# The second expert layer of an audio tower: features on partitions instead of tokens on partitions

## The edit

The second layer is turned: `w2` is the stationary operand, 64 features of two experts stand on the 128 partitions (two column groups of TensorE), and the 188 tokens of a sequence are in the free dimension. A unit is half of a sequence's experts (four, as two pairs), 8 units in all. The gates are transposed (`turn_weights`), multiplied out to 64 partitions for each expert by a matrix of ones (`spread_weights`), copied by ScalarE to `G`, multiplied by VectorE to `GY`, and `third` sums over the experts with `GY` as the stationary operand and two stacked identities (`fold_sb`), and brings the tokens back on partitions; `b2` is one more product with the turned gates. `finish` adds the residual. All of these products are fp32. The choice of the top two takes 11 steps instead of 16, three of them on 8 x 8 comparisons per token. POOL's additions, `weight_half`, `copy_tokens`, `total` and `bias_rows` are gone. The first layer's outputs rotate through three banks instead of four. Output DMAs wait for a whole sequence.

```diff
-        layer1 = (MC, s1[:, 0:512], s2[:, 1536:2048], s2[:, 512:1024])
-        layer2 = (s1[:, 512:1024], s2[:, 0:512], MB)
+        layer1 = (MC, s1[:, 0:512], s2[:, 1536:2048])
+        layer2 = (s1[:, 512:1024], s2[:, 0:512])
+        spread_at = s2[:, 512:1024]
...
+            def weights_turned(c):
+                act.wait_ge(wT_ready, c + 1)
+                nc.scalar.activation(wT[:, b0:b0 + count_b, :]..., MB[0:E, 0:count_b * LQ], ACT.Copy).then_inc(wT_out, 1)
+            def weights_spread(n):
+                act.wait_ge(g_ready, n + 1)
+                passed(act, y_read, 2 * (b - 1))
+                nc.scalar.activation(G[:, b % 2, 2 * v:2 * v + 2, :], spread_at[:, 0:2 * LQ]..., ACT.Copy).then_inc(g_out, 1)
...
+                if i == 1:
+                    nc.vector.tensor_tensor(above[:, t, :, :], over_rows(lg[:, t, :]), over_j(lg[:, t, :]), ALU.subtract)
+                elif i == 2:
+                    nc.vector.tensor_tensor(above[:, t, :, :], above[:, t, :, :], earlier..., ALU.is_gt)
+                elif i == 3:
+                    nc.vector.tensor_reduce(count[:, t, :]..., above[:, t, :, :], AX.X, ALU.add)
...
+            def weight(n):
+                b, v = n // 2, n % 2
+                dve.wait_ge(y_ready, n + 1)
+                dve.wait_ge(g_out, n + 1)
+                nc.vector.tensor_tensor(GY[:, b % 2, 2 * v:2 * v + 2, :], layer2[v][:, 0:2 * LQ]...,
+                                        G[:, b % 2, 2 * v:2 * v + 2, :], ALU.mult).then_inc(y_read, 1)
+            def finish(b):
+                dve.wait_ge(f_ready, b + 1)
+                nc.vector.tensor_tensor(yo[:, b, :, :]..., MB[0:HALF, 0:2 * C], hsel[:, b, :, :]..., ALU.add).then_inc(y_out, 1)
...
-                passed(pe, gelu_done, n - 3)
+                passed(pe, gelu_done, n - 2)
...
-                    mm(o, ones16[:, :], b2rows[:, :], start=True, stop=True)
-                for e in range(e0, e1):
-                    last = mm(o[:, (e - at) * C:(e - at + 1) * C], hT[:, e, m, :], w2[:, e, :], ...)
+            def spread_weights(n):
+                pe.wait_ge(wT_out, c + 1)
+                passed(pe, g_out, n)
+                for p in range(2):
+                    last = mm(spread_at[:, p * LQ:(p + 1) * LQ], spread_sb[:, 2 * v + p, :], wT[:, b, :], ...)
+            def second(n):
+                pe.wait_ge(gelu_done, E * b + 4 * v + 4)
+                passed(pe, y_read, n - 1)
+                for p in range(2):
+                    for k in range(2):
+                        last = mm(layer2[v][C * k:C * k + C, p * LQ:(p + 1) * LQ], w2[:, 4 * v + 2 * p + k, :],
+                                  hT[:, 4 * v + 2 * p + k, 2 * b:2 * b + 2, :]..., tile_position=(0, C * k), ...)
+            def third(n):
+                pe.wait_ge(y_read, n + 1)
+                for half in range(2):
+                    o = MB[0:HALF, half * C:(half + 1) * C]
+                    if v == 0:
+                        mm(o, wT[:, b, half * HALF:(half + 1) * HALF], b2sb[:, :], ...)
+                    for p in range(2 * v, 2 * v + 2):
+                        last = mm(o, GY[:, b % 2, p, half * HALF:(half + 1) * HALF], fold_sb[:, :], ...)
...
+            project(b)
+            transpose_normed(1)
+            first(1, 3)
+            first(1, 4)
+            turn_weights(0)
+            route(1)
+            first(1, 5)
+            spread_weights(0)
+            second(0)
...
+            first(3, 7)
+            second(7)
+            third(7)
```

More of the change, by code:

```diff
@@ L38 @@
 RSQRT = 11
-POOL_TILES = 6
 NORMED = 1 + RSQRT
 LENGTHS = 3 + RSQRT
-GATES = 16
+GATES = 11
+PAIRS = E // 2
+UNITS = 2 * B
 MAXTILES = 2 * max(count for _, count in CHUNKS)
@@ L173, in audio_tower @@
         b1raw = sb("b1raw", [E, HID])
[L174 to L177, removed]
+        b2sb = sb("b2sb", [E, C])
+        fold_sb = sb("fold_sb", [128, C])
+        spread_sb = sb("spread_sb", [E, PAIRS, 128])
         wr_raw = sb("wr_raw", [128, E])
@@ L195, in audio_tower @@
         lg = sb("lg", [HALF, 2 * B, E])
[L196 to L202, removed]
+        above = sb("above", [HALF, 2 * B, E, E])
+        count = sb("count", [HALF, 2 * B, E])
+        first_of = sb("first_of", [HALF, 2 * B, E])
+        sign = sb("sign", [HALF, 2 * B, E])
+        signed = sb("signed", [HALF, 2 * B, E])
+        halves = sb("halves", [HALF, 2 * B, E])
         dif = sb("dif", [HALF, 2 * B])
         th = sb("th", [HALF, 2 * B])
-        wa = sb("wa", [HALF, 2 * B])
-        wb = sb("wb", [HALF, 2 * B])
         wfull = sb("wfull", [HALF, 2 * B, E])
         hT = sb("hT", [HID, E, 2 * B, HALF])
-        yw = sb("yw", [HALF, 2 * B, E + 1, C])
+        wT = sb("wT", [E, B, LQ])
+        G = sb("G", [128, 2, PAIRS, LQ])
+        GY = sb("GY", [128, 2, PAIRS, LQ])
         yo = sb("yo", [HALF, B, 2, C])
@@ new lines, in audio_tower @@
+        layer2 = (s1[:, 512:1024], s2[:, 0:512])
+        spread_at = s2[:, 512:1024]
+        names = """c_wscore c_qkvw c_qkvb c_projw c_projb c_ls c_rel c_m1t c_m1b c_m2 c_moe c_moe2
+            const_pool const_dve const_act const_pe experts_ready flip_loaded dist_stored q_loaded
+            k_loaded products score ranks_row rank_done onehot_done gathered sel_out qT1_out
+            gate_steps ln_steps xn_done xnT_ready xnT_out qkv_ready qkv_out len_steps qn_done
+            stack_hi stack_lo t1_ready t1_out v_done s1_ready neg_max t2_ready t2_out s2_ready
+            exp_done pv_done oT_out to_ready on_done onT_ready onT_out pr_ready h_done norm_steps
+            xsT_ready xsT_out lg_ready gates0 gates1 gates2 th_done h_ready gelu_done y_ready
+            y_read y_out out_done wT_ready wT_out g_ready g_out f_ready spare""".split()
@@ L245, in audio_tower @@
          qn_done, stack_hi, stack_lo, t1_ready, t1_out, v_done, s1_ready, neg_max, t2_ready, t2_out,
[L246 to L248 removed]
+         s2_ready, exp_done, pv_done, oT_out, to_ready, on_done, onT_ready, onT_out, pr_ready,
@@ L249, in audio_tower @@
+         h_done, norm_steps, xsT_ready, xsT_out, lg_ready, gates0, gates1, gates2, th_done, h_ready,
+         gelu_done, y_ready, y_read, y_out, out_done, wT_ready, wT_out, g_ready, g_out, f_ready,
+         spare) = [S[n] for n in names]
         gates = (gates0, gates1, gates2)
@@ L273, in _ @@
             sp.dma_start(wr_raw[C:2 * C, :], Wr).then_inc(c_moe, 16)
-            for row in range(2):
-                sp.dma_start(b2raw[row:row + 1, :], b2.rearrange("(o e) d -> o (e d)", o=1)).then_inc(c_moe, 16)
+            sp.dma_start(b2sb[:, :], b2).then_inc(c_moe, 16)
+            sp.dma_start(fold_sb[:, :], fold).then_inc(c_moe, 16)
+            sp.dma_start(spread_sb[:, :, :], spread).then_inc(c_moe, 16)
             def shifted(part, at, step, rows, width):
@@ L363, in _ @@
             nc.gpsimd.tensor_tensor(w1s[:, :, 1, :], w1raw[:, :, :], w1s[:, :, 0, :], ALU.subtract)
[L364 to L376, removed]
+            nc.gpsimd.tensor_tensor(wrs[:, 1, :], wr_raw[:, :], wrs[:, 0, :], ALU.subtract).then_inc(experts_ready, 1)
         @block.scalar
@@ L467, in experts_input @@
                                      ACT.Copy).then_inc(xsT_out, 1)
[L469 to L481, removed]
+            def weights_turned(c):
+                act.wait_ge(wT_ready, c + 1)
+                b0, count_b = CHUNKS[c]
+                nc.scalar.activation(wT[:, b0:b0 + count_b, :].rearrange("e b l -> e (b l)"), MB[0:E, 0:count_b * LQ],
+                                     ACT.Copy).then_inc(wT_out, 1)
+            def weights_spread(n):
+                b, v = n // 2, n % 2
+                act.wait_ge(g_ready, n + 1)
+                passed(act, y_read, 2 * (b - 1))
+                nc.scalar.activation(G[:, b % 2, 2 * v:2 * v + 2, :], spread_at[:, 0:2 * LQ].rearrange("p (g l) -> p g l", g=2),
+                                     ACT.Copy).then_inc(g_out, 1)
             def gate_weight(c):
-                act.wait_ge(gates[c], 13)
+                act.wait_ge(gates[c], 8)
                 t = chunk_tiles(c)
-                nc.scalar.activation(th[:, t], dif[:, t], ACT.Tanh, scale=0.5).then_inc(th_done, 1)
+                nc.scalar.activation(th[:, t], dif[:, t], ACT.Tanh, scale=-0.5).then_inc(th_done, 1)
             def gelu(b, e):
@@ L586, in _ @@
                     gelu(b, e)
-                    if b == 0 and e == E - 1:
+                    n = E * b + e
+                    if n == 5:
                         gate_weight(0)
-                    if b == 1 and e == 2:
+                    if n == 10:
                         experts_input(1)
-                    if b == 2 and e == 3:
-                        copy_tokens(B - 1)
-                    if b == 2 and e == 6:
+                    if n == 11:
+                        weights_turned(0)
+                    if n == 13:
+                        weights_spread(0)
+                    if n == 15:
+                        weights_spread(1)
+                    if n == 17:
```

(239 more changed lines are left out.)

95 lines of the change are left out of this document (23 added, 72 removed).

## What the kernel has to compute

```python
xn = (x - mu) * rsqrt(var + EPS) * gamma + beta
logits = einsum('bsd,de->bse', xn, Wr) + br
top_vals, top_idx = top_k(logits, 2)
w = softmax(top_vals)
w_full = einsum('bsk,bske->bse', w, one_hot(top_idx, 8))
for e in range(8):
    h = gelu(einsum('bsd,dh->bsh', xn, W1[e]) + b1[e])        # 64 -> 128
    y = y + (einsum('bsh,hd->bsd', h, W2[e]) + b2[e]) * w_full[..., e, None]   # 128 -> 64
out = residual + y
```

## The kernel as it stood

| what | value |
|---|---|
| median of 3 runs | 118.91 us (118.04 to 119.3) |
| the profiled execution | 119.45 us; span of its slowest core 117.7 us |
| PE busy in the span | 100.0 us (85%), 843 instructions |
| DVE busy | 90.6 us (77%), 371 |
| ACT busy | 50.2 us (43%), 133 |
| POOL busy | 30.6 us (26%), 63 |
| 95 to 110 us: PE / DVE / ACT / POOL busy | 14.95 / 14.31 / 8.46 / 8.59 us |
| granted TensorE clock, 75 to 110 us | 1.00 |
| last TensorE record ends | 113.6 us |
| last VectorE record ends | 115.7 us |

### One profiled run, no edit

How to read it: one execution, slowest core, us unless ns; L and a number is a source line. 1 busy time by engine, 2 the same in 40 slices (tenths; PEclk the granted TensorE clock), 3 DMA queues, 4 the chain that set the end, 5 groups by cost and what they waited for, 6 DMA issues and landing times. The chain is left out here.

```text
span 117.7 us, 2465 instructions; the slowest of 8 cores (113.1 to 117.7 us)
## 1 busy us (share of the span) xinstructions
PE 100.0 (85%) x843; PEld 71.5 (61%) x843; DVE 90.6 (77%) x371; ACT 50.2 (43%) x133; POOL 30.6 (26%) x63
## 2 busy tenths in 40 slices
PE   2806999999685897979889988999899999999950
PEld 2803463899572275757248644875587587888840
DVE  4605958996979989355984788578979889999993
ACT  4100232303167303764238813553577965727330
POOL 7945173000040000300003590000000004757730
PEclk9995555559999755599999999999999999999995
DMA  1223170002893000000000000000000000000000
GB/s 23 25 46 86 20 170 0 3 12 56 151 143 51 0 6 0 6 0 0 0 6 0 0 0 0 0 6 0 0 0 8 0 0 6 8 8 11 18 12 16
DMA packets 8220, 2.63 MB, mean 22 GB/s; under 512 B 5531, under 2 KB 8196, under 8 KB 8208
## 3 DMA queue, kind: packets, MB, share of 16 engines
q1 hardware_dynamic: 7098, 2.47, 11.5%
q10 hardware_dynamic: 1110, 0.01, 0.5%
HBM read 2.27 MB, written 0.21 MB: 21 GB/s over the span
## 5 line engine op out<-in xcount | busy, mean ns | idle before, releaser
L737 DVE TENSOR_REDUCE stack<-s 94x2 f16<-94x374 f32 x32 | 17.1, 546 | 4.1 <-PE s L1110 3.8
L446 ACT ACTIVATE P<-s 94x376 f32<-94x376 f32 (+1 forms) x32 | 15.2, 478 | 8.2 <-PE s L1138 8.0
L1135 PE MATMUL s<-bias_k,flip 96*94 96x376 f16 (+1 forms) x64 | 17.5, 358 | 1.0 <-ACT qT L439 0.7
L372 POOL TENSOR_TENSOR yw<-yw 94x256 f32<-94x256 f32 (+2 forms) x18 | 9.1, 504 | 30.9 <-DVE yw L848 29.9
L1108 PE MATMUL s<-bias_q,flip 96*94 96x374 f16 x32 | 11.8, 368 | 3.5 <-DVE stack L737 2.0
L346 POOL TENSOR_TENSOR stack<-qn,stack 94x128 f16<-94x128 f32 x8 | 3.2, 424 | 44.1 <-ACT stack L421 44.1
L1236 PE MATMUL s<-ident 128*128 128x128 f16 (+1 forms) x114 | 11.9, 276 | 2.3 <-POOL ident L315 2.3
L1236 PEld LDWEIGHTS s<-ident 128*128 128x128 f16 (+1 forms) x114 | 10.9, 143 | 2.6 <-POOL ident L315 2.3
L493 ACT ACTIVATE hT<-s,b1c 128x188 f32<-128x188 f32 x32 | 11.2, 419 | 3.1 <-PE s L1202 2.9
L1138 PE MATMUL s<-qT,kT 128*94 128x188 f16 (+1 forms) x64 | 11.4, 262 | 0.0
L1110 PE MATMUL s<-kT,qT 128*94 128x374 f16 x32 | 11.1, 347 | 0.0
(11 more groups left out here) (174 smaller groups left out, 190.7 us busy)
## 6 DMA issues: line engine op xcount, KB each, us to landing
w1raw<-in_L_ffn_W_dram SPq DMA_DIRECT2D x2, 256.0 KB
bias_k<-dist_rows_dram SPq DMA_DIRECT2D x2, 212.2 KB, 7.9
bias_q<-dist_rows_dram SPq DMA_DIRECT2D x1, 421.5 KB, 6.8
X<-in_x_dram SPq DMA_DIRECT2D x4, 93.8 KB
w<-in_L_ffn_W_dram SPq DMA_DIRECT2D x1, 256.0 KB
out_dram<-yo SPq DMA_DIRECT2D x4, 23.5 KB
out_dram<-yo SPq DMA_DIRECT2D x4, 23.2 KB
flip<-shifts_dram SPq DMA_DIRECT2D x1, 52.9 KB, 2.0
```

The costliest lines, as they stand in the source:

```text
L372: nc.gpsimd.tensor_tensor(yw[:, m, 0:half, :], yw[:, m, 0:half, :], yw[:, m, half:2 * half, :], ALU.add).then_inc(y_sum, 1)
L446: nc.scalar.activation(P[0:rows, pair, 2 * k:2 * k + 2, :].rearrange("p j l -> p (j l)"), s2[0:rows, 512 * k:512 * k + 2 * LQ], ACT.Exp, s ...
L737: nc.vector.tensor_reduce(stack[:, b, half, 0, 2 * j:2 * j + 2, 24:25], s1[0:HALF, 512 * (n % 2):512 * (n % 2) + 2 * NSEL].rearrange("p (h ...
L1135: mm(s2[0:rows, at:at + 2 * LQ].rearrange("p (h l) -> p h l", h=2), flip16[:, r, 0:rows], bias_k[:, h0:h0 + 2, shear + r:shear + r + LQ], ...
```

## Measured

The edit cost 28.5% of the run time.

The changed kernel takes 152.15 us (median of 4 runs, 151.89 to 152.49) against 118.47 us of the kernel before in the same session: a ratio of 1.285, 95% interval 1.273 to 1.297. A small loss was forecast, 121.8 us; the loss is ten times that, 33.7 us.

What follows compares the result with a forecast made beforehand. TensorE, handing over last in the expert part, was taken to bound the kernel: 3.8 us more work, a shorter end, net about 2 us, plus 1 to 2 us of waits, about 3 us more: 121.8 us, range 118.6 to 124.5.

Steps and rivals of the forecast that it cites:

- TensorE hands over last: Expert part: TensorE ends at 113.6 us, VectorE's two sums at 115.7, output at 117.7; change relieves VectorE and POOL, loads TensorE.
- All durations taken at full clock: TensorE's expert-part work was priced from distances between starts, such as 0.16 us per first-layer product, with no clock term.
- Added work 17.4 us for 13.6 us: TensorE, expert part: turned layer 5.1, spreading 5.1, folding with bias 6.4, transposes 0.8 us replace 13.6 us; 3.8 us more.
- The layer's products, in pairs, cost 0.16 us each: Turned second layer on TensorE: 32 fp32 products over half the columns at 0.16 us each, 5.1 us.
- The rival: Paired products overlap at 0.08 us each, 2.5 us off; with present waits removed, end about 117.5 us; faster overall given 0.15.
- One to two microseconds of waits of TensorE beyond the present 1.4: Chain from gates through transpose, copies and spreading to multiplication ties three in-order engines, one first-layer bank fewer: 1 to 2 us.
- The sum: Whole change: about 2 us later if TensorE never waits, plus 1 to 2 us of waits, written as about 3 us more.
- A shorter end: After the last first-layer product about 3 us remain, 1.3 already counted; before, 2.1 us followed TensorE's end.

## Review

### Why the prediction was wrong

The main cause of the measured loss: the products that spread the gates over 64 partitions use 8 of TensorE's 128 rows, and with them in the mix the granted clock falls to 0.50 (1.2 GHz) between 97 and 107 us on all eight cores and stays there to the end. With the spreading fed on 128 rows, and nothing else changed but a larger constant and a fill of the added rows, the kernel took 133.03 instead of 152.15 us. The converse holds as well: sixteen products on 8 rows put into the kernel before took it from 119.07 to 142.71 us, and the same sixteen on 128 rows from 118.56 only to 122.84 us; at most 4 us of that difference are the dearer products (16 x 0.25 us at full clock), the rest is the clock. Of the 33.7 us lost, about 20 are the clock, and 13 the added work and waits of TensorE at full clock (132.25 us with 128 rows and dense products in the waits, against 119.07 us for the kernel before in the same session; from the last attention products to the end, 41.2 against 28.2 us on every core). A little over 1 us of the 20 is not clock but the dearer change between 8 and 128 rows (8 x 0.16 us, from 0.83 + 0.25 to 0.76 + 0.16 us for two spreading products and the product ahead of them).

Step by step:

- **TensorE hands over last, so relief on VectorE and POOL does not pay for more work on TensorE.** Right. VectorE's busy time fell by 8.5 us and POOL's by 12.2 us without any gain, and with the choice of the top two by counting as the only change (2.9 us less on VectorE) the kernel took 119.55 us against 118.5.
- **All durations taken at full clock.** This is the step that failed. The prediction summed TensorE's work from rows at a granted clock of 1.00 and never asked whether the new mix would keep it. Every product then cost 1.8 to 1.9 times as much (0.83 to 1.55 us for two spreading products, 0.79 to 1.45 us for a unit of the layer).
- **The trace before had warned, faintly.** Busy time of the kernel before by stretch (PE first, the granted clock third from the end; two lines of core 1, then one of core 0):

```profile
10.00:20.00 10.00, 10.00 (x29) 4.80 (x28) 8.01 (x30) 2.18 (x5) 4.52 (x6) 0.50 0.32 72
30.00:40.00 10.00, 6.99 (x69) 4.82 (x66) 8.87 (x34) 5.54 (x14) 1.24 (x4) 0.98 0.68 95
...
10.00:20.00 10.00, 10.00 (x29) 4.62 (x28) 8.15 (x31) 2.18 (x5) 4.34 (x6) 1.00 0.31 71
```

  On core 1 PE is busy 10.00 of 10 us from 10 to 20 us at a clock of 0.50. The clock had fallen at 8.8 us, in a wait of 4.16 us; what ran behind it were fp32 products, among them some on two rows, and it came back at 25.9 us, in a run of 128x128 fp16 products. From 30 to 40 us PE is busy only 6.99 us at 0.98. So a full busy share did not bring the clock back, and a partial one did not lose it. But on core 0, and on cores 4 and 6, the same products ran at 1.00 throughout: this stretch shows a mix that did not regain the clock, not one that lost it. The Trainium skill, "TensorE: Matmul & The Clock Gate", section "What's actually happening", says that the gate is set by how busy the engine has been recently. By that alone the clock would have stayed, and the time been about 13 us above before; the measurement decides otherwise: with sixteen 8-row products in the kernel before, the clock fell from 1.00 after 10 us without a wait, and stayed at 0.50 with PE busy 10.00 of 10 us.
- **Added work 17.4 us for 13.6 us.** The direction was right, the size too small. At full clock, by distances between starts in the kernel with 128 rows and filled waits (core 5): spreading about 6.1 us (5.1 forecast), the layer's products 6.3 us (5.1), folding and bias about 8.5 us (6.4), transposes 0.6 us (0.8); together some 21.5 us, about 8 us more than before and not 3.8. The rows taken for the price, the old second layer for folding and the four-group products for the rest, were of products between like neighbours. A bias product on 8 rows cost 0.30 us, not 0.16.
- **The layer's products, in pairs, cost 0.16 us each.** A quarter too little: 0.79 us for four, 0.20 each. The rival, that they overlap like the four-group ones at 0.08 us, did not occur.
- **One to two microseconds of waits of TensorE beyond the present 1.4.** Too few. In the kernel with 128 rows and dense products laid ahead of the waits, these products took about 6.2 us in all and 1 us of waiting was left. The present waits had been read too high: from 90 us to its last record TensorE is idle 0.33 us in the kernel before. So the waits grew by about 7 us. The longest part is one chain: VectorE waits 4.94 us (changed kernel, core 6, at full clock), in its order, for the tanh that ScalarE issues behind the fourth spreading copy, and the multiplication and TensorE's next transposes stand behind it.
- **The sum.** Even on its own terms it was short: 3.8 us of work less 0.4 us at the end (3 us less the 1.3 us counted already, against 2.1 us), plus 1 to 2 us of new waits, are 4.4 to 5.4 us, and 3 us were written. With the measured terms, about 8 us of work and about 7 us of waits less nearly 2 us at the end, it comes to the 13 us of full clock.
- **A shorter end.** Right in kind: after TensorE's last product there is one addition of 0.29 us where before it was 2.1 us, with two sums of 1.1 us. It saves under 2 us of the 33.

The waits matter in a second way. Filling them with 77 dense products, with the 8-row spreading left in, took the changed kernel from 152.15 to 142.85 us: it puts the fall off, but does not prevent it, with PE busy 10.00 of 10 us and the clock between 0.55 and 0.86. And with 128 rows but open waits the clock dipped for some 3 to 7 us on every core behind the longest waits and returned, and on six cores it fell again in the last 5 us or less. With 205 dense products all through the part, and the 8-row spreading left in, the clock held on six of eight cores. So it is the mix: the 8-row products are the main cause, dense products between them work against the fall, and the waits move its moment.

### What to carry to other kernels

A forecast for TensorE needs the clock as a term of its own: look in the page of before for stretches with high busy share and a clock of 0.50, see what kind of product ran there, and ask whether the change makes more of them. A product with few rows, as here the spreading of 8 gates by ones, is not cheap on TensorE because few rows are in use; if it must go there, padding it to all 128 rows with zero weights has as many columns to stream (0.76 us for two against 0.83 us) and here gave back 19 us. How many such products a mix bears is open: the kernel before has nine bias products on two rows in its expert part, and its clock stayed at 1.00 to TensorE's last product. And where a change moves work from VectorE to TensorE, first check which of the two sets the end.

### What the hardware did that I had not expected

- The same 16 products of 128x188 in fp32 changed a kernel by 19.9 us with the rows they were fed on, 8 or 128 (142.71 and 122.84 us); the clock fell with 8 and not with 128. Zeros as weights in the added rows were enough (152.15 to 133.03 us). Whether it is the rows switched on or the data that moves on them was not separated: the added rows carried ones or real data, never zeros.
- Adding work made a kernel faster: 205 products that nobody reads, 152.15 to 144.68 us.
- At full clock too, fewer rows were slower. An 8-row fp32 product between two 128-row ones cost 0.25 us more than a 128-row one (0.78 against 0.53 us for the pair). The Trainium skill, "TensorE: Matmul & The Clock Gate", section "LDWEIGHTS (loading the stationary operand)", says that a load depends on columns and not on rows; the shortest load records agree (181 ns with 8 rows, 188 ns with 128). The 0.25 us does not show in the load itself; what makes it was not tried.
- Which core falls first is partly chance: the same program had its fall at 97 us on core 0 and at 105 us on core 6, and their spans were 150.8 and 138.9 us; in the next execution core 0 took 143.1 us and cores 4 and 6 took 150.2 us.
